# Last chunk's second norm on VectorE, own queries between two halves of a key fold, GpSimd's copies grouped

**Profiler page.** How to read it: one execution, slowest core, us unless ns; L and a number is a source line. 1 busy time by engine, 2 the same in 40 slices (tenths; PEclk the granted TensorE clock), 3 DMA queues, 4 the chain that set the end, 5 groups by cost and what they waited for, 6 DMA issues and landing times.

```text
span 568.4 us, 9286 instructions; the slowest of 8 cores (563.9 to 568.4 us)
## 1 busy us (share of the span) xinstructions
PE 548.4 (96%) x3568; PEld 496.0 (87%) x3568; DVE 346.1 (61%) x700; ACT 289.6 (51%) x543; POOL 106.5 (19%) x65
## 2 busy tenths in 40 slices
PE   3899999999999999889999999999999999999996
PEld 2689878988888889778999999999999999999996
DVE  5855489978878884645555555555554455634553
ACT  2896753347256354644544444444444445765661
POOL 0166312010010000810011000000000000248781
PEclk9999999999999999899999999999999999999999
DMA  8611031000000000104011000000002002376860
GB/s 222 195 37 38 19 75 38 0 6 1 0 6 0 2 10 1 42 18 120 1 39 38 0 1 2 1 0 2 1 3 39 1 0 84 94 213 169 224 193 20
DMA packets 14014, 27.78 MB, mean 49 GB/s; under 512 B 2433, under 2 KB 7314, under 8 KB 13970
## 3 DMA queue, kind: packets, MB, share of 16 engines
q1 hardware_dynamic: 13970, 27.18, 17.6%
HBM read 26.63 MB, written 0.28 MB: 47 GB/s over the span
## 4 chain that ended last, share of the span: by engine, by line
PE 54%; DVE 1%; ACT 0%; issue 0%; DVEq 0%
PE ps L1361 17%; PE ps L1335 16%; PE ps L1442 6%; PE ps L1351 5%; PE ps L1452 3%; PE ps L1406 2%; PE ps L1420 2%; PE ps L1369 1%; PE ps L1380 0%; DVE mx L1653 0%; ACT pr L1511 0%; PE ps L1430 0%; ACT w0h L1545 0%; DVE w0l L1683 0%; ACT w0h L1518 0%
## 5 line engine op out<-in xcount | busy, mean ns | idle before, releaser
L1653 DVE TENSOR_REDUCE mx<-ps 128x1 f32<-128x1024 f32 (+7 forms) x48 | 43.5, 913 | 72.5 <-PE ps L1335 71.4
L1361 PE MATMUL ps<-w0l,w0h 128*128 128x256 f32 x272 | 77.0, 283 | 0.0
L1361 PE MATMUL ps<-w0h,w0l 128*128 128x256 f32 x272 | 77.0, 283 | 0.0
L1361 PE MATMUL ps<-w0h 128*128 128x256 f32 x272 | 76.9, 283 | 0.0
L1518 ACT ACTIVATE w0h<-ps 128x512 fp32r<-128x512 f32 x68 | 37.2, 596 | 59.2 <-PE ps L1351 59.0
L1511 ACT ACTIVATE pr<-ps,nb 128x1024 f32<-128x1024 f32 (+7 forms) x48 | 41.1, 862 | 47.4 <-DVE nb L1663 41.2
L1641 POOL TENSOR_TENSOR w0l<-pr,w0h 128x768 fp32r<-128x768 f32 x14 | 26.6, 1906 | 200.7 <-ACT w0h L1545 200.5
L1335 PE MATMUL ps<-xTh,qkh 128*128 128x512 f32 (+2 forms) x156 | 59.7, 383 | 0.5 <-PEq L262 0.5
L1335 PE MATMUL ps<-xTh,qkl 128*128 128x512 f32 (+2 forms) x156 | 56.8, 364 | 0.0
L1335 PE MATMUL ps<-xTl,qkh 128*128 128x512 f32 (+2 forms) x156 | 56.6, 363 | 0.0
L453 PE MATMUL ps<-xTh,w0h 128*128 128x512 f32 x128 | 52.3, 409 | 0.4 <-DVE ks L882 0.4
(11 more groups left out here) (232 smaller groups left out, 1325.0 us busy)
## 6 DMA issues: line engine op xcount, KB each, us to landing
pr<-in_wexp SPq DMA_DIRECT2D x14, 384.0 KB, 5.9
stg<-in_wexp SPq DMA_DIRECT2D x11, 384.0 KB, 6.4
stg<-in_w SPq DMA_DIRECT2D x6, 512.0 KB, 5.6
stg<-in_wk SPq DMA_DIRECT2D x4, 512.0 KB, 4.0
stg<-in_wv SPq DMA_DIRECT2D x4, 512.0 KB, 9.0
stg<-in_wo SPq DMA_DIRECT2D x4, 512.0 KB, 5.1
acc<-in_x SPq DMA_DIRECT2D x3, 512.0 KB, 9.7
cst<-ctab SPq DMA_DIRECT2D x8, 128.0 KB, 6.6
```

The source lines that it names most:

```text
L1361: e = nc.tensor.matmul(ps[:, 6 + u % 2, 0:D], pt[a][:, t, :], w[b][:, token_tile(t - at):token_tile(t - at) + D], start=t == at and k == 0 ...
L1653: nc.vector.tensor_reduce(mx[:, i % 2, x:x + 1], flat(a, b), AX.X, ALU.max).then_inc(mx_rdy, 1)
```

**Timings so far.**

| | us |
|---|---|
| median of 3 runs | 568.03 |
| lowest and highest | 567.63, 568.31 |
| the profiled execution, its time | 570.23 |
| its span on the slowest core, core 6 | 568.4 |
| spans of the eight cores | 563.9 to 568.4 |

**Computes.**

```python
x = L0_attn_hidden_states                       # 2048 x 256
xn = _layernorm(x)
x = x + linear_attention(xn) + gated_ffn_2to4(xn)        # layer 0
xn = _layernorm(x)                              # the second norm
x = x + causal_attention(xn, 16 heads of 128) + moe(xn, 16 experts, top 4) # layer 1

# _layernorm: (x - mean) / sqrt(var + 1e-5), no weights
# causal_attention: q = (x @ Wq + bq).reshape(b, h, t, dh), k likewise,
#   logits = q k^T / sqrt(128), masked softmax, times v, @ Wo
```

**Change tried.** It has three parts, and an entry of `ring` moves with the second.

1. The norm of the last chunk (n = 3) moves from ScalarE to VectorE. There it stands directly behind the reciprocal in `second_scale(3)`, as four TENSOR_SCALAR instructions (subtract the mean, multiply by rstd), and takes the wait for `own_in[3]` with it. The product of line 962 is no longer computed for this chunk. The other three chunks stay as they are.
2. The third key fold is cut into two halves of two heads. `own_queries(3)` on TensorE and `own_query(3)` on ScalarE stand between the halves instead of behind the fold. In `ring`, `("lq", 3)` moves ahead of `("qk", 10)`.
3. GpSimd makes the high copies of all four chunks first, and then the four subtractions, where it alternated before.

```diff
-    ring += [..., ("turn2", 3), ("qk", 8), ("qk", 10), ("lq", 3), ("qk", 12), ("qk", 14)]
+    ring += [..., ("turn2", 3), ("qk", 8), ("lq", 3), ("qk", 10), ("qk", 12), ("qk", 14)]
@@ TensorE
-            def key_fold(n):
+            def key_fold(n, first=0, last=HW):
                 pe.wait_ge(wk_in[n], 16)
                 pe.wait_ge(lq_rdy, (n + 1) * QP)
-                for h in range(n * HW, (n + 1) * HW):
+                for h in range(n * HW + first, n * HW + last):
...
             second_turn(3)
-            key_fold(2)
+            key_fold(2, 0, HW // 2)
             own_queries(3)
+            key_fold(2, HW // 2, HW)
             key_fold(3)
@@ ScalarE
             own_query(2)
-            second_norm(3)
             key_fold_hi(1)
             second_input_hi(3)
-            key_fold_hi(2)
+            key_fold_hi(2, 0, HW // 2)
             own_query(3)
+            key_fold_hi(2, HW // 2, HW)
             key_fold_hi(3)
@@ GpSimd
             for n in range(NCH):
-                normed(n)
+                normed_hi(n)
+            for n in range(NCH):
+                normed_lo(n)
@@ VectorE, in second_scale
                 dve.wait_ge(rstd2_rdy, 2 * n + 1)
+                if n == NCH - 1:
+                    second_norm(n)
+                    return
                 nc.vector.scalar_tensor_tensor(nb[:, s], mv[:, s, 0], -1.0, rstd[:, s], ALU.mult, ALU.mult).then_inc(rstd2_rdy, 1)
+
+            def second_norm(n):
+                dve.wait_ge(own_in[n], 16 * TC)
+                for t in range(n * TC, (n + 1) * TC):
+                    nc.vector.tensor_scalar(acc[:, t, :], acc[:, t, :], mv[:, t, 0:1], rstd[:, t:t + 1], ALU.subtract, ALU.mult).then_inc(xn2_rdy, 1)
```

More of the change, by code:

```diff
@@ L223, in layer0 @@
         ring += [("gu", u + 2), ("gu", u + 3), ("gu", u + 4), ("bc", n), ("gu", u + 5), ("gu", u + 6), ("gu", u + 7)]
-    ring += [("lq", 0), ("lq", 1), ("qk", 0), ("qk", 2), ("turn2", 2), ("lq", 2), ("qk", 4), ("qk", 6), ("turn2", 3), ("qk", 8), ("qk", 10), ("lq", 3), ("qk", 12), ("qk", 14)]
+    ring += [("lq", 0), ("lq", 1), ("qk", 0), ("qk", 2), ("turn2", 2), ("lq", 2), ("qk", 4), ("qk", 6), ("turn2", 3), ("qk", 8), ("lq", 3), ("qk", 10), ("qk", 12), ("qk", 14)]
     def pair(kind, n):
@@ L685, in own_query, with key_fold_hi @@
                     nc.scalar.activation(query_out(n, p), ps[:, pair("lq", n) + p, :], ACT.Identity, bias=bq[:, p:p + 1]).then_inc(lq_rdy, 1)
-            def key_fold_hi(n):
+            def key_fold_hi(n, first=0, last=HW):
                 if n == 0:
@@ L808, in output_bias, with normed_hi, normed_lo @@
                 nc.gpsimd.tensor_tensor(acc[:, tiles(n), :], acc[:, tiles(n), :], bo[:].unsqueeze(1).broadcast_to([P, TC, D]), ALU.add).then_inc(bo_add, 1)
-            def normed(n):
+            def normed_hi(n):
                 pool.wait_ge(xn2_rdy, (n + 1) * TC)
                 nc.gpsimd.tensor_copy(tokens(0, n), acc[:, tiles(n), :]).then_inc(xn_hi, 1)
+            def normed_lo(n):
                 pool.wait_ge(xn_hi, n + 1)
```

**Predicted.** TensorE, busy 96% of the slowest core's span, was taken as the bound, losing time at the first layer's end. Weighted gains, 0.61 x 4.2 + 0.39 x 3.0 = 3.7 us, from 568.03 gave 564.3 us, range 562.9 to 566.2.

**Outcome.** New time over old: 0.9941, so faster.

The changed kernel takes 565.25 us (median of 4 runs, 563.48 to 565.55), the kernel before 568.11 us (median of 4, 567.63 to 568.31). The medians differ by 2.9 us. The ratio of all these runs is 0.9941, 95% interval 0.9928 to 0.9954, which is 3.4 us less, with an interval from 2.6 to 4.1 us. The forecast was 564.3 in a range from 562.9 to 566.2.

A forecast was written before the change was run, and what follows sets the result against it.

The forecast's parts named there:

- Start of the norm: Last chunk's norm on VectorE starts when the last own-row copy lands, 1.8 us after issue: 231.4, between 231.3 and 231.5.
- The norm's price: Four TENSOR_SCALARs on VectorE for the last chunk: 408 ns each, 1.38 us for four, as line 864 shows.
- The rival with two elements at a time: VectorE's norm runs two elements per step, at most 0.6 us less: 563.7 us; chance 0.03.
- Norm beside GpSimd: GpSimd's delay of VectorE's norm: bounds 0 and 2.2 us, taken as 0 because GpSimd's copies go first.
- Third fold: Third key fold on TensorE, end of first layer: starts at 234.22, 1.31 us earlier, with 0.7 us of idleness left.
- Half fold as cover: Half the third fold, 1.67 us, covers the own queries' trip through ScalarE; 1.2 us wait gone, 0.47 us to spare.
- The seam: End of the first layer on TensorE: fourth fold starts 4.20 us earlier on core 6, 2.51 on core 2.
- The clock at the seam: Half clock in the third fold, costing 1.69 us, disappears; rival that it still falls: gain 2.5, 565.5 us, chance 0.09.
- The clock elsewhere: PEclk, TensorE's granted clock, would be 1.00 throughout on all cores in the changed profile.
- The experts give it back: Rival: cores starting closer together lose up to 1.4 us in line 1442's experts, weights arriving by DMA: 565.7 us; chance 0.10.
- one of my own signs of being wrong: Signs: norms over 0.5 us each, own queries waiting between the halves, or half clock on the slowest core.
- Does the slowest core of an unprofiled run carry the fall?: Chance 0.61 that the slowest core has the half-clock fall and gains 4.2 us, else 3.0: 3.7 us together.

The follow-up runs named there:

- the run with two queues: Changed kernel, but ScalarE's queue issues two of the last chunk's four own-row copies, SyncE's the other two: 565.06 us in one run.
- the repeat: The changed kernel once more, unedited, beside another kernel on the same chip: 565.7 us, ratio 0.9954 to the kernel before.
- the kernel with two queues: Changed kernel with own-row copies split over ScalarE's and SyncE's queues and GpSimd's addition to `resid` behind two weight subtractions: 565.3 us, ratio 0.9941.

**Why the prediction was right, and where it missed.**

- **Start of the norm.** Predicted: when the last copy lands, 1.8 us after its issue. Core 6 reaches the place 0.1 us earlier in this execution; corrected for that, the norm starts at 231.6 where I said 231.4. Right to 0.2 us, and the run with two queues shows the cause.
- **The norm's price.** 0.41 us each (405 to 414 ns), 1.38 us for four: right. The rival with two elements at a time is out.
- **Norm beside GpSimd.** Taken as 0 by virtue of the order, with 2.2 us as the other end. The 0 was right. The end was too low: without the order the norm is 4.6 us longer, of which 3.8 reach TensorE, as two subtractions and a copy stand in the way, not one subtraction.
- **Third fold.** Predicted 234.22, found 234.19, or 234.3 corrected. Remaining idleness 0.7 predicted, 0.52 found. ScalarE's copies, two subtractions and 0.15 us to start: right.
- **Half fold as cover.** No wait before the fourth fold; its slack of 0.47 us was enough. Part 3 alone is worth 1.3 us where the sum had 1.20.
- **The seam.** 4.20 and 2.51 us were forecast, 4.2 and 2.5 found. GpSimd ends at 243.3 on both accounts and waits 3.4 us where I said some 3; line 960 takes 170 ns.
- **The clock at the seam.** No fall on 16 of 16 cores in the two profiles of the changed kernel, nor on 32 of 32 in the four profiles with two queues; 3 of 8 before. Which of the two, the gap or its breaking up of the transposes, decides is open: with the gap of 1.12 to 1.13 us and the broken-up transposes left in place (the norm on ScalarE) four of four undisturbed cores kept their clock, which at 5 in 8 per core happens once in seven times, and with 1.8 to 1.9 us in front of whole transposes six of eight lost it.
- **The clock elsewhere: wrong.** I wrote that PEclk would be 1.00 throughout on all cores, and took core 2 as a core without a loss. The fall near 27 us was in the trace of before, on core 2 itself, and I had read windows around the seam only. Half clock on the slowest core was one of my own signs of being wrong, and it came: core 7 has it near 27 us and core 1 near 256.
- **The experts give it back.** They don't: from the first to the last of line 1456 it is 50.9 to 52.5 us, where line 1442 had 50.9 to 52.4. The longest stretch is on core 7, one of the two slowest.

**The weakest step** is the last of the sum, "Does the slowest core of an unprofiled run carry the fall?", 0.61 x 4.2 + 0.39 x 3.0 = 3.7 us. The measured gain is 2.9 us by the medians and 3.4 by the ratio, and in the repeat 3.2 by the medians (568.9 before), 2.6 by the ratio (interval 1.7 to 3.5) and 2.6 by the mean span. The term is too large by 0.3 to 1.1 us; the first interval, 2.6 to 4.1, still holds it, the repeat's doesn't. The reason is better shown than the size. I had taken the seam's fall as nearly the only thing that makes a core slow. In fact the slowest core is picked by that fall, the one near 27 us, the landing of the input and of the output, the experts' stage, and now and then the collision at line 1807. Core 6, from which I worked, had three of them in that execution: the seam's fall, 1.4 us more of experts than core 5, and an output copy that landed 1.8 us later than core 2's. A core that is rid of the first is replaced by one that has another: the slowest core had a mean granted clock of 0.998 or less in 12 of 13 runs of the kernel before, and still in 9 of 13 of the changed kernel, which has no fall at the seam in its profiles. What remains for sure is what every core gains: 2.5 us. With that figure alone the sum gives 565.5, a quarter of a microsecond from the result. So the mechanism at the seam was right in its parts, the step from the seam to the slowest core was an estimate with too few losses in it, and that the range held owes something to its width.

**What to carry to other kernels.**

Before moving work to VectorE, look at what GpSimd has under way at that moment: a norm of 1.4 us became one of 5.9 us, and a change that gains some 0.5% with GpSimd's operations reordered loses 0.4% without. Where the time is that of the slowest of several cores, count for certain only what every core gains, and list the losses of every core over the whole span before giving one of them the blame; the mean span over the cores can show a difference of 1 us that the slowest core hides. When work waits for another engine's copy of a result, half of an independent block placed in between covers the trip; here that was worth 1.3 us and cost nothing that the trace shows.

**What I had not expected of the hardware.**

- VectorE's norm, from SBUF to SBUF with one source, runs at 408 ns for 256 elements and still is held for whole operations of GpSimd, a plain copy among them (1.12 us for the norm instruction that met one). The batch-norm statistics (1.41 us for four), the reciprocal (0.18 us) and subtractions from PSUM (0.6 us each) are not held; the 128x4 TENSOR_SCALAR behind the statistics is (466 ns for 170).
- GpSimd's start 0.05 us ahead is enough: line 1807 took 1.26 us on that core and 0.19 on seven, and with TensorE's fall behind it that core lost some 2.8 us.
- In one execution the same two gaps, 1.09 to 1.13 and 0.43 us around the same eight transposes, led to half clock on four cores and not on three (the eighth, with 1.73 us, fell too). In the last profile of the kernel with two queues such gaps, 1.09 to 1.77 and 0.43 us, led to it on none of eight.
- A fall costs 1.7 us at the seam, near 27 us and near 256 us alike: about 3.4 us in which the granted clock is 0.50. With GpSimd's order undone most cores had twice that.
